# Experts' stage: VectorE's order at pair 2, silu's table behind root and sigmoid, the turn at pair 16

### What is the reference?

```python
logits = xf @ gate_weight.T
scores = sigmoid(logits)
sfc = scores + e_score_correction_bias
# 4 of 8 groups by their maximum, then 6 of 32 experts; ties go to the lower index
tw = scores of the chosen / (their sum + 1e-20) * 2.5
combine = zeros(T, 32) with tw at the chosen experts
def expert_step(acc, inp):
    gu, dn, c = inp
    g = xf @ gu[:I].T
    u = xf @ gu[I:].T
    o = silu(g) * u @ dn.T
    return (acc + c[:, None] * o, None)
routed = scan(expert_step) over 32 experts
shared_out = (silu(xf @ shared_gate_w.T) * (xf @ shared_up_w.T)) @ shared_down_w.T
# around it:
h = layernorm(x) * (1 + cb) + sb
x = x + gb * (routed + shared_out)
```

### What was edited?

VectorE does the reciprocal of the next group's deviation (`diagonal`) and the residual of the group before ahead of pair 2's two products, and in this order. ScalarE runs a silu on one column into an unused tile right behind the root and right behind the sigmoid. The turn of the routing weights moves from pair 15 to pair 16, on TensorE and on ScalarE.

```diff
+        unused = sb("unused", [P, 1])
...
             def body(i, s, first=False, last=False):
-                between = {} if last else {0: centre, 1: var, 3: spread, 5: route, 15: turn}
+                between = {} if last else {0: centre, 1: var, 3: spread, 5: route, 16: turn}
...
+            def silu_table():
+                nc.scalar.activation(unused[:], k.epsc[:], ACT.Silu)
+
             def deviation(i, s):
                 norm_std_act(nc, k, act, ln, i + 1, ps_col)
+                silu_table()
...
                 nc.scalar.activation(score[:], ps_route, ACT.Sigmoid).then_inc(sig_done, 1)
+                silu_table()
...
-                between = {} if last else {0: (scale_square,), 1: (deviation,), 4: (shift, high_h), 5: (score_all,), 15: (turn,)}
+                between = {} if last else {0: (scale_square,), 1: (deviation,), 4: (shift, high_h), 5: (score_all,), 16: (turn,)}
...
                 for p in range(NP):
-                    hidden(i, s, p, router)
+                    if p == 2 and not last:
+                        diagonal(i + 1, 1 - s)
                     if p == LAG - 1 and not first:
                         residual(i - 1)
+                    hidden(i, s, p, router)
                     if not last:
-                        if p == 2:
-                            diagonal(i + 1, 1 - s)
-                        elif p == 3:
+                        if p == 3:
                             divide(i + 1, 1 - s)
```

### What does the profiler show before the change?

The page is one execution under the profiler, slowest core; times in us unless marked ns, Lnnn a source line. Parts: engine busy times, 40 slices in busy tenths (PEclk is TensorE's granted clock), DMA queues, the critical chain, the costliest instruction groups (busy, mean ns, idle before and its releaser), DMA issues. The chain is left out here.

```text
span 2449.7 us, 44257 instructions
## 1 busy us (share of the span) xinstructions
PE 1972.9 (81%) x13907; PEld 1361.8 (56%) x13907; DVE 1724.5 (70%) x3616; ACT 1222.1 (50%) x2352; POOL 660.1 (27%) x524
## 2 busy tenths in 40 slices
PE   4765788878885999999999999899899897466665
PEld 2433455555553766676676676566666665233333
DVE  5664666666664776677677676588888887489887
ACT  2533444444444656556565664455655554344442
POOL 0330000000001444444444445112221211144443
PEclk9998999999997999999999999899999999688887
DMA  5663222222210000000000000000000000011110
GB/s 199 177 182 88 65 61 64 60 60 60 61 51 1 1 1 1 0 0 0 0 0 0 0 0 1 1 0 0 0 0 0 0 0 0 31 39 39 39 39 22
DMA packets 113074, 82.00 MB, mean 33 GB/s; under 512 B 14248, under 2 KB 105632, under 8 KB 112384
## 3 DMA queue, kind: packets, MB, share of 16 engines
q1 hardware_dynamic: 109144, 75.09, 10.4%
q10 hardware_dynamic: 3880, 6.28, 0.8%
HBM read 49.83 MB, written 27.30 MB: 31 GB/s over the span
## 5 line engine op out<-in xcount | busy, mean ns | idle before, releaser
L1136 POOL TENSOR_TENSOR b_hidlow<-b_hid,b_hidhigh 128x512 fp32r<-128x512 f32 x272 | 350.4, 1288 | 402.8 <-ACT b_hidhigh L1174 402.8
L873 ACT ACTIVATE a_prob<-a_t 128x512 f32<-128x512 f32 x384 | 208.4, 595 | 190.5 <-PE a_t L755 190.5
L911 DVE TENSOR_REDUCE a_negmax<-a_s 128x4 f32<-128x1024 f32 (+1 forms) x192 | 234.6, 1222 | 91.0 <-PE a_s L729 91.0
L1305 DVE TENSOR_TENSOR b_gu<-b_act_g,b_u 128x512 f32<-128x512 f32 x256 | 174.3, 681 | 170.8 <-ACT b_act_g L1194 170.7
L1194 ACT ACTIVATE b_act_g<-b_g 128x512 f32<-128x512 f32 x272 | 162.8, 598 | 219.7 <-PE b_c L1092 204.3
L1174 ACT CAST b_hidhigh<-b_hid 128x512 fp32r<-128x512 f32 x272 | 167.6, 616 | 52.2 <-DVE b_hid L1314 52.2
L1103 PE MATMUL b_out<-b_hidhigh,b_wdhigh 128*128 128x512 f32 x272 | 156.0, 573 | 30.0 <-DVE xT L1320 28.6
L1314 DVE TENSOR_TENSOR b_hid<-b_gu,b_c 128x512 f32<-128x512 f32 x256 | 174.2, 681 | 4.2
L687 POOL COPY a_vst<-v 128x256 f32 (+1 forms) x32 | 12.8, 401 | 515.5 <-PE a_oT L780 515.5
L749 PE MATMUL a_t<-a_mT,selm 64*128 64x256 bf16 (+1 forms) x1024 | 99.4, 244 | 44.5 <-ACT a_prob L873 44.5
L1663 POOL TENSOR_TENSOR c_adtu<-upto,c_adt 128x512 f32<-128x512 f32 x64 | 64.7, 1041 | 257.8 <-DVE c_adt L1742 257.8
(11 more groups left out here) (337 smaller groups left out, 4940.9 us busy)
## 6 DMA issues: line engine op xcount, KB each, us to landing
parts_q<-a_partq SPq DMA_DIRECT2D x128, 128.0 KB, 2.3
a_qst<-parts_q SPq DMA_DIRECT2D x128, 128.0 KB
a_kst<-parts_k SPq DMA_DIRECT2D x256, 48.0 KB
parts_k<-a_partk SPq DMA_DIRECT2D x48, 128.0 KB, 2.4
a_kst<-parts_k SPq DMA_DIRECT2D x128, 32.0 KB
d_xg<-xT SPq DMA_DIRECT2D x16, 256.0 KB, 2.3
d_mod<-modrows SPq DMA_DIRECT2D x16, 256.0 KB, 3.1
out<-xT SPq DMA_DIRECT2D x16, 256.0 KB, 2.0
```

What stands on the lines that cost most here:

```text
L873: nc.scalar.activation(out, src, ACT.Exp, scale=float(HD) ** -0.5).then_inc(exp_done, 1)
L911: nc.vector.tensor_reduce(out, src, X, ALU.max, negate=True).then_inc(max_done, 1)
L1136: nc.gpsimd.tensor_tensor(hidp[1][:, slot, :], hid[:, (p + s) % 2, :], hidp[0][:, slot, :].bitcast(F32), ALU.subtract).then_inc(hlow_done, 1)
L1305: nc.vector.tensor_tensor(gu[:, (p + s) % 2, :], act_g[:, (p + s) % 2, :], ps_u[(p + s) % 2][:], ALU.mult).then_inc(gu_done, 1)
```

### How fast was the old version?

| what | value |
|---|---|
| time, median of 3 | 2448.6 us (2447.87 to 2451.05) |
| the profiled execution's time, its span | 2451.84 us, 2449.7 us |
| granted clock over the span | 0.941 |
| busy over the span: PE, DVE, ACT, POOL | 81%, 70%, 50%, 27% |
| 1100 to 1146 us, about one group of the stage: PE, DVE, ACT, POOL busy | 42.83, 33.08, 28.71, 22.06 us of 46 |
| silu of the experts' stage | first at 787.2 us, last at 1524.3 us; 272 in all, mean 598 ns |
| table loads ahead of such a silu | 31, 1283 ns each |

### What was expected?

The prediction took TensorE to set the pace of the experts' stage. Removing two waits a group takes 47 us off, with 2 us back; it wrote 2448.6 - 47 = about 2402 us, range 2394 to 2413.

### Faster or slower?

The edit saved 2.6% of the run time.

| | before | after |
|---|---|---|
| time, median of 4 runs each | 2449.82 us (2447.87 to 2453.66) | 2385.65 us (2382.23 to 2387.91) |
| the profiled execution's time, its span | 2451.84, 2449.7 us | 2387.12, 2385.0 us |
| first to last silu of the experts' stage | 787.2 to 1524.3: 737.1 us | 790.7 to 1460.7: 670.0 us |

The ratio is 0.9735, 95% interval 0.9717 to 0.9753: 64 us less. All of it, and 3 us more, lies in the experts' stage (67.1 us).

The account below looks back on a forecast made before the run.

Parts of the forecast that it names:

- TensorE idle in two places of a group: Experts' stage: 27.9 us idle ahead of first down products, 14.1 us ahead of the turn's transposes, over fourteen groups; both go.
- The residual can run as soon as the last down product is done: VectorE at pair 2: residual placed first starts near 1119.95, ends near 1120.85, before TensorE's 1121.46; whole 2.08 us goes.
- 47 us for both waits, and 1 to 2 us of understatement: Experts' stage: 15 x (2.08 + 1.08) = 47 us off; overlapping matmul records make idle times understate by 1 to 2 us.
- 2 us back for the copy of the routing weights: ScalarE's copy after the turn, needed by the next group's pair 0 selection product: estimated 0.1 to 0.2 us a group.
- VectorE as the next wait, 10 us back: Experts' stage: VectorE, full from pair 6 to 15, turns into the next wait and gives back 10 us.
- The early table load: ScalarE, behind the root: load about 0.4 us earlier, less one tiny activation of 0.26; only adds slack.
- the clock stood on the wrong side: Experts' stage: strongest opposing case, TensorE without pauses granted less clock; 8% lost gives about 2457 us; 0.03 for slower overall.

### Why the prediction had the two waits right and the clock wrong

The kernel went from 2449.8 to 2385.7 us. TensorE sets the pace of the experts' stage, and the change took its two waits out of the groups, and with the longer one the stretches at half clock that followed it. That shortened the stage from 737.1 to 670.0 us, and the 67.1 us are made up as follows:

| part | us | from which run |
|---|---|---|
| the wait for the residual (12 times 2.08 us, three times less) | 33.7 | VectorE's new order alone, 49.4 less in the stage, without the clock's 15.7 |
| half clock behind that wait | 15.7 | the pause filled with eight matmuls whose result nobody reads, the down product still waiting for the residual |
| the wait of the turn | 17.6 | new order and turn (670.1) against new order alone (687.7) |
| the early silu table load | 0.1, not told from 0 | whole change (670.0) against new order and turn (670.1) |

- **TensorE idle in two places of a group, both going.** Right. The prediction named the pause of 2.08 us ahead of a group's first down product and that of 1.08 us ahead of the turn's transposes. After the change neither is there, and TensorE is busy for 42.3 of 42.3 us of a group.
- **The residual can run as soon as the last down product is done.** Right: it starts 0.29 us behind its end and finishes 0.14 us before it is needed.
- **47 us for both waits, and 1 to 2 us of understatement.** Somewhat small, by two errors that partly cancel. The count was high: it took fifteen waits of 2.08 us for the residual, where there were twelve and three shorter ones, so that both waits together were 44.7 us of idle time (28.6 and 16.1). The understatement was low. From the starts of the matmuls a group at full clock went from 45.87 to 42.38 us, which is 3.49 and not 3.16 us: an idle row counts from the modelled end of the last matmul, 0.39 us behind its start, while the next one could have started 0.23 us behind it. That is 0.33 us a group, about 5 us in all. Over the stage the waits gave 51.4 us (67.1 less 15.7), 4.4 more than 47.
- **2 us back for the copy of the routing weights.** It hardly came: after the change weight loads waited 0.8 us in all for that copy, in three groups.
- **VectorE as the next wait, 10 us back.** It did not come: after the change TensorE has no idle row between 840 and 1420 us.
- **The early table load (a silu on one column right behind the root and the sigmoid) only adds slack.** True in the new order: without it the kernel took 2384.7 us, the same. In the old order it was worth 20.5 us (2430.5 against 2451.0), because pair 2's silu held up the residual: the twelve pauses of 2.08 us shrank to 1.58 us, and none of those brought the clock down.
- **The step that failed: the clock stood on the wrong side, and the sum had no term for it.** The prediction took the granted clock as a danger, of a TensorE without pauses getting less, which would have cost time. The trace of before already showed the contrary. Groups with a granted clock of 0.96 were 47.44 us long and those with 1.00 45.87 us, and the half-speed stretch followed the 2.08 us pause. The prediction did not ask where in a group of 0.96 the loss lay. Ten groups of 1.57 us are 15.7 us. With them added back, 2385.7 us becomes 2401.4, next to the stated 2402; that it comes so near is partly luck, since the waits gave 4.4 us more than 47 and the 2 us never came back, but 3 us of this are missing outside the stage. The missing 15.7 us put the time below the stated range, which began at 2394.

The clock's part is shown and not only argued: eight matmuls that nobody reads, put into the pause, made the kernel 15 us faster (2435.9 against 2451.0, ratio 0.9933, interval 0.9917 to 0.9950), although TensorE then did more and the down product waited for the same thing. Two matmuls, which leave 1.6 us of pause, had the same effect (2436.0 against 2453.0), and the early table load, which leaves 1.6 us in another way, removed the stretches too.

The Trainium skill, page "TensorE: Matmul & The Clock Gate", section "What's actually happening", says that the array's default state is the throttled one and that activity releases it. The trace agrees in direction: 0.50 behind a pause, 1.00 in a stage without one. The same section of the Trainium skill says that the window of the activity monitor is free-running, that is, it does not restart with the kernel.

With the turn alone moved, twelve pauses were still 2.08 us long, but at a group period of 44.7 us only two of them were followed by a stretch at half clock, where ten of twelve were before. The trace of before shows a pattern in this. In five groups in a row the half-speed stretch began 0.1, 0.4, 0.8, 1.1 and 1.5 us behind the end of the pause, each time about 0.35 us later; the sixth pause had none, and with the seventh it began at 0.3 us again. With the turn moved, the two began 1.2 and 1.5 us behind it. So not only the length of a pause but also its place in time seems to decide, which would fit the free-running window. This is read from two traces and not tested: no run moved a pause of 2.08 us and nothing else.

### What carries over to other kernels?

Price a pause of the engine that sets the pace by the period with and without it, and look at the granted clock right behind it: here the pause for the residual was worth 33.7 us, and 15.7 us more that a list of waits doesn't show. If another engine waits for a step (here the residual), put nothing ahead of it that itself waits for something (here pair 2's products, for a silu). Then check whether work that was to speed up that something (here the early table load) is still of use. Effects of single parts don't add up when they share such a loss: VectorE's order, the turn and the early table load alone gave 49, 29 and 21 us, together 64 and not 98.

### What did the runs show of the hardware that was not expected?

- In this stage a pause of TensorE of 2.08 us was followed by a stretch at 0.50 of the clock ten times out of twelve before, at a net cost of 1.57 us each. A pause of 1.6 us never was, in either of two kernels (early table load, two matmuls in the pause), nor one of 1.08 us at the turn.
- With the turn moved, the same pause of 2.08 us brought two such stretches in twelve, at a shorter period of the groups.
- A table load costs its 1.28 us and no more here: the root that needs one starts at 1118.40, 1.30 us behind the start of the load at 1117.10, with ScalarE busy up to 1117.09. The Trainium skill, page "ScalarE: Activation LUTs", section "What ACT_TABLE_LOAD costs", adds a drain of about 1.38 us to each change of set; no such time stands between the rows of this trace.

```profile
1116.48 0.61 ACT L1174 CAST b_hidhigh<-b_hid 128x512 fp32r<-128x512 f32 x1
1117.10 1.28 ACT L359 ACT_TABLE_LOAD   x1
1118.40 0.26 ACT L359 ACTIVATE b_ln_rstd<-b_ln,epsc 128x4 f32<-128x4 f32 x1
```
